# Expert outputs of a dense mixture layer: weights standing, inner values streaming in two float32r parts

## The edit

The output product of part 7 is turned round: the output weights, split into two float32r parts, stand, and the inner values, also split into two float32r parts, stream by 512 columns; twelve products per expert leave the output transposed, with the tokens along the free axis. ScalarE writes the high part of the inner values straight from PSUM; VectorE writes their float32 values; GpSimd subtracts to get the low part. The parts have one buffer, so writing them waits until the output products of the expert before have read them. The gates are stored in DRAM and loaded again as rows spread over all partitions. VectorE multiplies the output by them, GpSimd adds the product into a sum, and after the eighth expert TensorE transposes the sum and VectorE adds it to x. Part 4's addition of the gathered rows is done for each token tile as soon as its two gathers have landed, together with its statistics.

```diff
     def moe(l, s, between={}):
+        if s == 0:
+            do("split_tokens", l, 0)
+            do("turn_gates", 0, gen())
+            do("spread_gates", 0)
         for e in range(E + 1):
...
             if e < E and (s or e > 1):
                 hidden(l, s, e)
+            if e < E:
+                do("split_hidden", s, e)
+                do("split_outputs", s, e)
             for step in between.get(e, ()):
                 step()
...
             if e:
                 do("expert_out", l, s, e - 1, gen())
+        do("turn_sum", s, gen())
...
-               28: (lambda: do("combine", 0), lambda: norm_stats(4, 0)), 29: (lambda: norm_apply(4, 0),),
+               25: (lambda: do("combine", 0, 0),), 26: (lambda: do("combine", 0, 1),), 27: (lambda: do("combine", 0, 2),),
+               28: (lambda: do("combine", 0, 3), lambda: norm_stats(4, 0)), 29: (lambda: norm_apply(4, 0),),
...
+        hidden_all = sb("hidden_parts", [128, 2, FT, 640], mybir.dt.float32r)
+        hidden_parts = [hidden_all[:, n, :, 0:L] for n in range(2)]
...
# TensorE
             def expert_out(l, s, e, i):
-                out_of(l, s, e, i, "pj")
+                pe.wait_ge(*outputs_low.at(s, e))
+                for f in range(FT):
+                    pe.wait_ge(*hidden_low.at(s, e, f))
+                    if f == 0:
+                        take(i)
+                    wh, wl = [a[:, 128 * f:128 * f + 128] for a in output_parts[e % 2]]
+                    hh, hl = [a[:, f, :] for a in hidden_parts]
+                    mm(slot(i, L), wh, hh, start=f == 0, stop=False)
+                    mm(slot(i, L), wl, hh, start=False, stop=False)
+                    last = mm(slot(i, L), wh, hl, start=False, stop=f == FT - 1)
+                    if f < FT - 1:
+                        last.then_inc(*part_read.mark(s, e, f))
+                last.then_inc(*filled[i].mark("out", l, s, e))
+
+            def turn_sum(s, i):
+                pe.wait_ge(*summed_ready.at(s, E - 1))
+                take(i)
+                for t in range(NT):
+                    last = tr(slot(i, 128, at=128 * t), summed[s][:, 128 * t:128 * t + 128], 128)
+                last.then_inc(*filled[i].mark("sum", s))
...
# ScalarE
             def hidden(l, s, e, fi, i):
                 act.wait_ge(*filled[i].at("hid", l, s, e, fi))
+                if in_parts(l, s, e):
+                    output_read(act, *expert_before(s, e), fi)
+                    f(hidden_parts[0][:, fi, :], slot(i, L), ACT.Relu, bias=V("b1_3", 4 * e + fi)).then_inc(*hidden_high.mark(s, e, fi))
+                    return
...
+            def split_outputs(s, e):
...
+                f(output_parts[e % 2][0], W["pj"][:, 512 * e:512 * e + 512], ACT.Copy).then_inc(*outputs_high.mark(s, e))
...
# GpSimd
+            def split_hidden(s, e):
+                for fi in range(FT):
+                    if (s, e) != (0, 0):
+                        output_read(pool, *expert_before(s, e), fi)
+                    pool.wait_ge(*hidden_high.at(s, e, fi))
+                    if in_parts(7, s, e):
+                        pool.wait_ge(*reader_did("hid", 7, s, e, fi))
+                    nc.gpsimd.tensor_tensor(hidden_parts[1][:, fi, :], tokens_of[e % 2][:, fi, :], hidden_parts[0][:, fi, :].bitcast(F32), ALU.subtract)\
+                        .then_inc(*hidden_low.mark(s, e, fi))
+
+            def expert_out(l, s, e, i):
+                pool.wait_ge(*reader_did("gb", s))
+                pool.wait_ge(*reader_did("out", l, s, e))
+                if e:
+                    pool.wait_ge(*summed_ready.at(s, e - 1))
+                nc.gpsimd.tensor_tensor(summed[s], gated[(E * s + e) % 2], summed[s], ALU.add).then_inc(*summed_ready.mark(s, e))
...
# VectorE
+            def hidden(l, s, e, fi, i):
+                if not in_parts(l, s, e):
+                    return
+                dve.wait_ge(*hidden_high.at(s, e, fi))
+                v.tensor_scalar(tokens_of[e % 2][:, fi, :], slot(i, L), V("b1_3", 4 * e + fi), 0.0, ALU.add, ALU.max)\
+                    .then_inc(*free[i].mark("hid", l, s, e, fi))
+
+            def split_outputs(s, e):
+                dve.wait_ge(*outputs_high.at(s, e))
+                high, low = output_parts[e % 2]
+                v.tensor_tensor(low, W["pj"][:, 512 * e:512 * e + 512], high.bitcast(F32), ALU.subtract).then_inc(*outputs_low.mark(s, e))
+
             def expert_out(l, s, e, i):
                 dve.wait_ge(*filled[i].at("out", l, s, e))
-                for t in range(NT):
-                    last = v.scalar_tensor_tensor(x[:, s, t, :], slot(i, 128, at=128 * t),
-                                                  gt[:, s, 7, E * t + e:E * t + e + 1], x[:, s, t, :],
-                                                  ALU.mult, ALU.add)
...
+                n = E * s + e
+                dve.wait_ge(gates_in[n % 4].sem, it[0] * 64 + 16 * (n // 4) + 16)
...
+                v.tensor_tensor(gated[n % 2], slot(i, L), gate_cols[n % 4], ALU.mult).then_inc(*free[i].mark("out", l, s, e))
+
+            def turn_sum(s, i):
+                dve.wait_ge(*filled[i].at("sum", s))
+                xs = x[:, s, :, :].rearrange("p t d -> p (t d)")
+                v.tensor_tensor(xs, slot(i, L), xs, ALU.add).then_inc(*free[i].mark("sum", s))
...
-            def combine(s):
-                dve.wait_ge(gathered[s].sem, it[0] * 128 + 128)
-                for n in range(2 * NT):
...
+            def combine(s, t):
+                dve.wait_ge(gathered[s][t].sem, it[0] * 32 + 32)
+                for n in (t, NT + t):
+                    link(v.scalar_tensor_tensor(x[:, s, t, :], back[s][:, 128 * n:128 * n + 128], plc[:, s, 48 + n:49 + n],
+                                                x[:, s, t, :], ALU.mult, ALU.add))
+                v.bn_stats(stat[:, s, t, :], x[:, s, t, :]).then_inc(*stats_ready.mark(4, s, t))
```

More of the change, by code:

```diff
@@ L361, in moe @@
     def moe(l, s, between={}):
+        if s == 0:
+            do("split_tokens", l, 0)
+            do("turn_gates", 0, gen())
+            do("spread_gates", 0)
         for e in range(E + 1):
-            if s == 0 and e == 0:
-                do("split_tokens", l, 0)
             if e + 1 < E and in_parts(l, s, e + 1):
@@ L370, in moe @@
                 hidden(l, s, e)
+            if e < E:
+                do("split_hidden", s, e)
+                do("split_outputs", s, e)
             for step in between.get(e, ()):
                 step()
-            if e in (2, 3) and l == 7:
-                do(("turn_gates", "gate_bias")[e - 2], s, gen())
+            if s == 0 and e == 6:
+                do("turn_gates", 1, gen())
+                do("spread_gates", 1)
+            if e == 1:
+                do("gate_bias", s, gen())
             if e:
                 do("expert_out", l, s, e - 1, gen())
+        do("turn_sum", s, gen())
     between = {3: (lambda: norm_turn(3, 1),), 4: (lambda: do("logits", 3, 1, gen()), lambda: gates(3, 1, 0)),
@@ L403, in cycle @@
                 do("couple", s, c, half, twists[s])
-    small_attention(4, {0: (lambda: do("rows_back", 1),), 6: (lambda: do("combine", 1), lambda: norm_stats(4, 1)),
-                        7: (lambda: norm_apply(4, 1),),
+    small_attention(4, {0: (lambda: do("rows_back", 1),), 4: (lambda: do("combine", 1, 0),), 5: (lambda: do("combine", 1, 1),),
+                        6: (lambda: do("combine", 1, 2),), 7: (lambda: do("combine", 1, 3), lambda: norm_stats(4, 1)),
                         8: (lambda: do("warm", gen.next(), 18), lambda: norm_turn(4, 1), lambda: do("project_queries", 4, 1, turn(), turn())),
@@ L411, in schedule @@
                         19: (lambda: cycle(0, 2), lambda: do("global_net", 0, 2, gen())),
-                        20: (lambda: do("global_net", 0, 3, None), lambda: cycle(0, 3))})
+                        20: (lambda: do("global_net", 0, 3, None), lambda: cycle(0, 3))},
+                    {7: (lambda: norm_apply(4, 1),)})
     late = 7
@@ L522, in program @@
         arenaB = sb("arenaB", [128, 5 * L])
-        arenaD = sb("arenaD", [128, 5120])
+        with nc.sbuf_tensor("arenaD", [128, 5120], F32) as arenaD:
+            pass
+        hidden_all = sb("hidden_parts", [128, 2, FT, 640], mybir.dt.float32r)
+        hidden_parts = [hidden_all[:, n, :, 0:L] for n in range(2)]
         probs = sb("probs", [128, 4464])
@@ L562, in program @@
         cmp = probs[:, 3696:3696 + 3 * NT * E * E].rearrange("p (n c) -> p n c", n=3)
-        gT = arenaD[0:E, 4096:4096 + L]
+        gT = arenaB[0:E, 2048:2048 + L]
         v1 = [a[:, :].rearrange("p (c n) -> p c n", c=5) for a in (arenaA, arenaD)]
@@ L570, in program @@
         F32R = mybir.dt.float32r
+        tokens_of = [hid[:, n] for n in range(2)]
+        gated = [probs[:, 1024 + 512 * n:1536 + 512 * n] for n in range(2)]
+        summed = [probs[:, 512 * s:512 * s + 512] for s in range(NS)]
+        gate_cols = [arenaB[:, 512 * n:512 * n + 512] for n in range(4)]
```

(108 more changed lines are left out.)

## The program it belongs to

```python
def _L3_ffn_ref(x, Wr, br, W1, b1, W2, b2):     # part 7: B, T, H, F, E = 2, 256, 128, 512, 8
    probs = jax.nn.softmax(x @ Wr + br, axis=-1)
    ...
    gate = probs * keep
    h = jax.nn.relu(jnp.einsum('bth,ehf->betf', x, W1) + b1[None, :, None, :])
    y = jnp.einsum('betf,efh->beth', h, W2) + b2[None, :, None, :]
    return jnp.einsum('bte,beth->bth', gate, y)
...
x = x + jnp.tanh(g_ffn[1]) * _L1_ffn_ref(_layernorm(x, axis=-1), ...)      # part 3
x = x + jnp.tanh(g_xattn[2]) * _L2_xattn_ref(_layernorm(x, axis=-1), ...)  # part 4
...
x = x + jnp.tanh(g_ffn[3]) * _L3_ffn_ref(_layernorm(x, axis=-1), ...)      # part 7
```

## Where the time went without the edit

| what | value |
|---|---|
| median of 3 runs | 1406.57 us (1400.63 to 1407.8) |
| the profiled execution, its own time | 1400.12 us |
| its span | 1398.3 us |
| TensorE matmuls busy | 1277.0 us, 91% |
| VectorE busy | 786.9 us, 56% |
| ScalarE busy | 705.8 us, 50% |
| GpSimd busy | 205.5 us, 15% |
| part 7 of the second pair, 1300 to 1395 us: TensorE, VectorE, ScalarE, GpSimd busy | 93.62, 32.03, 41.62, 0.00 us |
| gathered rows added to x, eight VectorE operations at 1099.9 us | 2.31 us |
| the eight gathers before it for s = 1, first to last issue | 1117.14 to 1126.01 us |

### Its profile

The page is one execution under the profiler, slowest core; times in us unless marked ns, Lnnn a source line. Parts: engine busy times, 40 slices in busy tenths (PEclk is TensorE's granted clock), DMA queues, the critical chain, the costliest instruction groups (busy, mean ns, idle before and its releaser), DMA issues.

```text
span 1398.3 us, 24369 instructions
## 1 busy us (share of the span) xinstructions
PE 1277.0 (91%) x9050; PEld 1133.7 (81%) x9050; DVE 786.9 (56%) x2139; ACT 705.8 (50%) x1490; POOL 205.5 (15%) x196
## 2 busy tenths in 40 slices
PE   5898899999998988999987988999999988899998
PEld 4697689999996766879955967999999877587898
DVE  6675555666327647653357836556743366486522
ACT  5663465656533364445447535556463335545443
POOL 1054100002232002000012620000203220110000
PEclk9999999999999999999999999999999989999999
DMA  7000000004573000000000000000228430000000
GB/s 279 1 1 1 1 1 1 2 1 165 174 256 130 24 1 5 1 1 16 1 16 1 1 1 0 2 1 1 101 80 282 150 136 1 1 1 1 1 8 9
DMA packets 30530, 64.94 MB, mean 46 GB/s; under 512 B 3374, under 2 KB 19024, under 8 KB 29648
## 3 DMA queue, kind: packets, MB, share of 16 engines
q1 hardware_dynamic: 15728, 49.56, 10.0%
q10 hardware_dynamic: 12640, 9.62, 2.1%
q0 software_dynamic: 2048, 4.20, 0.9%
HBM read 54.33 MB, written 9.04 MB: 45 GB/s over the span
## 4 chain that ended last, share of the span: by engine, by line
PE 67%; DVE 15%; ACT 7%; issue 4%; POOL 3%; DMA 3%; SPq 0%; DVEq 0%; ACTq 0%; POOLq 0%
PE psum L795 58%; PE psum L842 9%; ACT probs L1214 2%; DVE xn L1587 2%; DVE probs L1731 2%; DMA arenaA<-rows_dram 1%; DVE query_parts L1829 1%; ACT arenaB L1214 1%; POOL rs L1461 1%; POOL rows_dram L1499 1%; POOL arenaA L1507 1%; ACT query_parts L1214 1%; DVE arenaC L1639 1%; ACT arenaA L1214 1%; DMA rows_dram<-xn,row_at 1%
## 5 line engine op out<-in xcount | busy, mean ns | idle before, releaser
L1214 ACT ACTIVATE arenaB<-psum 128x512 f32<-128x512 f32 x448 | 168.2, 427 | 105.9 <-PE psum L842 104.9
L1214 ACT ACTIVATE arenaA<-psum,vec 128x512 f32<-128x512 f32 (+1 forms) x208 | 125.4, 615 | 153.1 <-PE psum L795 152.6
L795 PE MATMUL psum<-arenaD,arenaB 128*128 128x128 f32 (+2 forms) x1440 | 186.8, 279 | 7.4 <-ACT arenaB L1214 7.4
L795 PE MATMUL psum<-moe,arenaA 128*128 128x128 f32 x1504 | 187.2, 279 | 3.3 <-DVE gt L1760 1.6
L795 PEld LDWEIGHTS psum<-arenaD,arenaB 128*128 128x128 f32 (+1 forms) x1440 | 177.6, 196 | 12.8 <-ACT arenaB L1214 11.8
L795 PEld LDWEIGHTS psum<-moe,arenaA 128*128 128x128 f32 x1504 | 180.7, 196 | 8.4 <-issue 3.8
L1214 ACT ACTIVATE probs<-probs,nmax 128x589 f32<-128x589 f32 x128 | 100.9, 789 | 152.8 <-DVEq L1734 152.6
L842 PE MATMUL psum<-w_first,probs 128*128 128x128 f32 (+2 forms) x1120 | 161.2, 275 | 9.3 <-ACT arenaB L1214 6.9
L1461 POOL TENSOR_TENSOR rs<-ve,half_power 128x4 f32<-128x4 f32 x36 | 37.4, 1039 | 787.4 <-DVE ve L1569 783.6
L842 PEld LDWEIGHTS psum<-w_first,probs 128*128 128x128 f32 (+2 forms) x1120 | 131.9, 144 | 16.6 <-DVE probs L1742 5.6
L1731 DVE CUSTOM_DVE_ANT_0 probs<-psum,shift 128x589 f32<-128x589 f32 x128 | 98.6, 771 | 82.4 <-PE psum L795 80.1
(11 more groups left out here) (224 smaller groups left out, 2041.8 us busy)
## 6 DMA issues: line engine op xcount, KB each, us to landing
moe<-in_w_moe_dram SPq DMA_DIRECT2D x60, 512.0 KB, 5.4
moe<-in_w_moe_dram SPq DMA_DIRECT2D x2, 4096.0 KB, 12.5
moe<-in_w_folds_dram SPq DMA_DIRECT2D x3, 1024.0 KB, 10.6
outs_dram<-arenaC ACTq DMA_DIRECT2D x8, 384.0 KB, 5.6
rows_dram<-arenaB SPq DMA_DIRECT2D x2, 960.0 KB, 12.8
arenaA<-rows_dram SPq DMA_DIRECT2D x2, 768.0 KB, 5.7
arenaA<-rows_dram ACTq DMA_DIRECT2D x2, 768.0 KB, 10.4
w_l<-in_w_l_dram ACTq DMA_DIRECT2D x1, 1500.0 KB, 15.9
```

The source lines that it names most:

```text
L795: return nc.tensor.matmul(out, lhsT, rhs, start=start, stop=stop, skip_group_check=shared)
L1214: return nc.scalar.activation(out, in_, func, **kw)
```

## Measured

Run time went up by 4.2%.

The changed kernel took 1461.3 us (1456.52 to 1469.35) against 1403.6 us: a ratio of 1.0416, 95% interval 1.0354 to 1.0478, slower by some 58 us. Its profiled execution took 1458.89 us, with a span of 1457.1 us.

A forecast was written before the change was run, and what follows sets the result against it. It took GpSimd, held off by VectorE, to bound layer 7's turn at 7.1 us: +25 us for 32 turns, +10 us for four drains, -8 us for layer 4, sum +27 us, about 1433 us; 8 in 10 between 1400 and 1466.

The forecast's parts named there:

- mechanism for a turn: Layer 7, one expert's turn: five GpSimd operations need 6.35 us against TensorE's 5.66 us; with VectorE's subtractions, 7.1 us.
- term for the first halves of layer 7: Layer 7, first halves: priced like the second, turns of 7.1 instead of 6.32 us and a drain some 2.5 us longer.
- term for layer 4: Layer 4 combined by tiles: additions and statistics mostly hidden behind the gathers, about 2 us in four places, -8 us.
- TensorE would need 5.66 us for an expert instead of 6.32 us: Layer 7, TensorE per expert: twelve streaming products replace 32 float32 passes of 3.49 us, giving about 2 x 2.83 us.
- Five GpSimd operations would need 6.35 us, more than TensorE: Layer 7, per expert: four subtractions and one addition on GpSimd at 1.27 us each, as much as the old turn.
- The case for the other side: Layer 7: a GpSimd operation takes 1.01 us without collision, TensorE limits at 5.66 us, about 1387 us; faster 0.17.
- VectorE's subtractions would hold GpSimd off, and a turn would take 7.1 us: Layer 7: two VectorE subtractions per expert delay GpSimd, turn up to 7.73 us; 7.1 us taken, +25 us over 32 turns.
- the row that spoke for a collision: Profile row of one slow GpSimd copy, 2.25 us, beside VectorE copies of 1.28 us; basis for a turn up to 7.73 us.
- Each of the four halves of layer 7 would lose the same: Layer 7: every half has turns of 7.1 instead of 6.32 us and ends with a drain some 2.5 us longer.
- the term of +35 us: Layer 7 in all: +25 us for 32 longer turns and +10 us for the drains of the four halves.

## Afterwards

### Why the prediction held in its direction and fell short in size

The forecast was +27 us, 1433 us, and 1461.3 us came. Its mechanism for a turn was right; its term for the first halves of layer 7 left a cause out, and its term for layer 4, of the other sign, was less than half of what came.

- **TensorE would need 5.66 us for an expert instead of 6.32 us.** Right: with the low part of the inner values set to zero by a memset, so that GpSimd is no limit, a turn took 5.52 us.
- **Five GpSimd operations would need 6.35 us, more than TensorE.** Right: with VectorE's two subtractions from SBUF taken away they ran end to end at 6.25 us a turn. The case for the other side, that one operation takes 1.01 us, is out; it takes 1.25 us.
- **VectorE's subtractions would hold GpSimd off, and a turn would take 7.1 us.** Right in kind: 7.14 us, with GpSimd without a gap; without those subtractions a turn took 6.25 us and the kernel 1433.7 us, 28 us less. That the figure met within 0.04 us is luck: 7.1 was a choice between 6.35 and 7.73 us, and the row that spoke for a collision showed VectorE copies with one SBUF input, not subtractions with two. The Trainium skill, "SBUF — State Buffer", section "Who interferes with whom", says that a VectorE instruction with two SBUF inputs contends with a GpSimd one that reads SBUF and not with one that only writes it. The traces agree: the VectorE subtraction for the output weights took 1.64 us (median) with GpSimd's subtractions and 0.68 us with its memsets, and the one for the hidden weights 0.92 and 0.68 us.
- **Each of the four halves of layer 7 would lose the same: eight turns and a drain of 2.5 us, 8.7 us.** This step failed. The second halves lost 9.4 and 9.9 us, but the first halves lost 23.5 and 23.7 us: the term of +35 us measured +66 us in the trace, and +74 us with layer 7 changed alone (1477.9 us; there the second halves lost 11.9 and 12.3 us). I had priced the turns by GpSimd alone and left out that VectorE's list in a first half also holds the second sequence's normalisation, logits and gates. That list now has the inner values, two subtractions held up by GpSimd and the product with the gates on it, and TensorE, in its own order, waited 2.23, 3.51 and 3.98 us for results of it; after the wait of 3.51 us it ran at 1.2 GHz (5.46 us for what takes 2.91 us, granted clock 0.50), and the granted clock of the half fell from 0.97 to 0.85.

  In the kernel before, the wait of 3.51 us was one of 0.79 us. The wait of 3.98 us stands at transposes of the second sequence's gates, which the change moved from the second half, where they did not wait, into the first; what this placement alone costs, no run shows. Four turns of the half took 9.4 to 10.9 us, and they are those with the second sequence's normalisation, logits and gates. Most of the loss goes back to GpSimd too: with memsets in place of its subtractions a first half came down from 77.5 to 62.8 us. VectorE's operations for the gates were held up as well: a product of 256 columns that took 0.42 us in the kernel before took 1.04 us. Leaving out the VectorE chain of the second sequence's gates brought its two turns from 9.51 and 10.83 to 7.64 and 7.81 us, which gave 5.8 us in a first half and 6 us in the run; that chain alone is not the reason, and no run takes the normalisation and the logits out.
- **Adding layer 4's gathered rows tile by tile would give 8 us, about 2 us in each of four places.** Right in sign, wrong in place, and under half in size: alone in the kernel before it gave 18 us (ratio 0.9873). Only two of the four places, the second sequence's, had waited for gathers. There TensorE had waited 3.91 and 3.78 us behind VectorE and then run at the low clock, and these two gave 4.2 and 7.1 of the 16.2 us by which the span shrank. I had counted the additions and the statistics, and neither TensorE's wait nor its clock.

The main cause of the slowdown: the low part of the inner values is made by GpSimd, four two-input operations per expert that the output products wait for, and these and VectorE's subtractions hold each other up. With memsets in place of GpSimd's subtractions the kernel took 1416.6 us instead of 1461.3 us, and a turn 5.52 us instead of 7.14 us.

What stays open: even with memsets the kernel is 0.9% slower than before, although TensorE has 0.8 us less to do per turn. The first halves still took 62.8 us and the second 53.8 us where eight turns of 5.52 us are 44.2 us. The trace shows waits at the start of the first half and at the end of each; an order of steps that was to fill the seam between the halves took 1463.2 us and only moved its wait, so what the seam costs is not shown. The gates now also go through DRAM and come back as rows; in the trace of the changed kernel's layer 7 no engine's wait is put down to these loads.

### What to carry to other kernels

Price a product that gets cheaper on TensorE together with the operations that feed it: 32 passes of 3.49 us became twelve products that take 2.76 us where nothing holds them up, and brought five GpSimd operations of 1.25 us into every turn. An operation given to an idle engine is not free when it and a busy engine's operations hold each other up; count both delays, here 0.89 us a turn on GpSimd, and about 1 us and 0.24 us (medians) on the two VectorE subtractions of a turn. And read each stage's list of the in-order engines: the same eight turns cost 9 to 12 us more where VectorE had room and 23 to 24 us more where it also worked for the next sequence.

### What the hardware showed that I had not expected

The delay goes both ways, and on VectorE it comes close to a whole operation of GpSimd (1.25 us): next to GpSimd's subtractions a VectorE subtraction of 0.68 us took up to 1.81 us, and GpSimd's four took 5.94 us instead of 5.04 us. A GpSimd addition that started 0.22 us after a VectorE subtraction of 0.68 us took 1.62 us instead of 1.28 us.

A wait can cost TensorE more than its length: after 3.51 us of it, twelve products took 5.46 us instead of 2.91 us; in layer 4, after 3.91 us, ten small products took 2.25 us instead of 1.31 us. It does not always: after a wait of 2.23 us and four transposes, twelve products took 2.98 us. And the same work need not get the same clock: behind the same wait of 2.18 us between the two halves, the next 24 products took 5.74 us in the changed kernel and 7.32 us with its layer 4 put back, so that second halves with the same instructions took 62.0 and 64.6 us, at granted clocks of 0.97 and 0.92.
